# Graph layer with residual and layer norm on one core: steps of the softmax, the weights, the first load, the last rounds and the last scatters rearranged

## The diff under test

In `schedule()`, `after()` hands out softmax phases as before, and one more hand-out (`middle()`) comes in each round ahead of `e(6, z)`; the list of phases has one more empty place, behind phase 8. In the rounds after the last chunk was gathered (`late`), the two dense steps at the end of the round with four normalisations become one step near the round's start and one at its end, each with two normalisations, one right behind the step and one more. Mh is made as C·ETA·D plus a scaled product instead of by subtract, scale and add; its first part no longer waits for a matmul. The head weights are loaded ahead of U, and their exponential stands ahead of the copies of the product. The load of block 0 stands ahead of that of the edge sources, and block 2 waits until block 0 is in. The last chunk's four scatters each wait for a count of their own.

```diff
@@ schedule()
+        def middle():
+            if mid:
+                order.extend(mid.pop(0))
+
         def after():
             normalise(1)
-            if mid:
-                order.extend(mid.pop(0))
+            middle()
...
-        last = p - 1
+        last, late = p - 1, i > CHUNKS
...
         dense(); q(0); after(); q(11, last)
+        if late:
+            d(1, 1); normalise(1)
         q(1); e(0); after(); q(12, last)
...
-        dense(); e(6, z); after(); q(6)
+        dense(); middle(); e(6, z); after(); q(6)
...
             mid = [[("M", g, 1), ("M", g, 2)], [],
-                   [("M", g, 3), ("M", g, 4)], [], [("M", g, 5), ("M", g, 6)], [], [("M", g, 7)], [("M", g, 8)],
+                   [("M", g, 3), ("M", g, 4)], [], [("M", g, 5), ("M", g, 6)], [], [("M", g, 7)], [("M", g, 8)], [],
                    [("M", g, 9), ("M", g, 10)], [], [("M", g, 11), ("M", g, 12)], [("M", g, 13), ("T", g * GC)]]
         dense(); after(); q(7); q(8); q(9)
-        if i > CHUNKS:
-            d(2, 2)
+        if late:
+            d(1, 1); normalise(1)
         e(3); after(); q(10)
@@ sync
-            sp.dma_start(src_i[:Q, :], src.rearrange("(q c) -> q c", q=Q)).then_inc(s_in, 16)
-            sp.wait_ge(u_in, 16 * HALVES)
...
+            load_x(0)
+            sp.dma_start(src_i[:Q, :], src.rearrange("(q c) -> q c", q=Q)).then_inc(s_in, 16)
+            sp.wait_ge(u_in, 16 * HALVES)
             for it in ORDER:
-                if it[0] == "L":
+                if it[0] == "L" and it[1] > 0:
+                    if it[1] == 2:
+                        sp.wait_ge(x_in[PLACES[0][0]], 16)
                     load_x(it[1])
@@ gpsimd
-                need = pool.value_load(need_i[0:1, i:i + 1], min_val=1, max_val=NBLOCKS)
-                pool.wait_ge(dense_done, need)
-                pool.sem_inc(gate, 1)
+                tiles_need = [pool.value_load(need_i[0:1, i + u:i + u + 1], min_val=1, max_val=NBLOCKS)
+                              for u in range(CT if i == CHUNKS - 1 else 1)]
                 for u in range(CT):
                     t = i * CT + u
+                    if u < len(tiles_need):
+                        pool.wait_ge(dense_done, tiles_need[u])
+                        pool.sem_inc(gate, 1)
@@ tensor
-            pe.wait_ge(w_act, 2)
+            pe.wait_ge(w_act, 3)
...
-            pe.wait_ge(w_dve, 15)
+            pe.wait_ge(w_dve, 14)
...
-            pe.wait_ge(w_dve, 17)
...
             def x_gradient(n):
                 y = Y["D", n]
+                if n == 0:
+                    pe.wait_ge(w_dve, 16)
@@ scalar
+            act.dma_start(hw[:, :], head_w.rearrange("(a k) -> a k", a=1).to_broadcast([P, K])).then_inc(h_in, 16)
             for h in range(HALVES):
                 act.dma_start(U_sb[:, h, :].rearrange("p (k r) -> p k r", k=K),
                               U[:, h * P:(h + 1) * P, :].rearrange("k p r -> p k r")).then_inc(u_in, 16)
-            act.dma_start(hw[:, :], head_w.rearrange("(a k) -> a k", a=1).to_broadcast([P, K])).then_inc(h_in, 16)
+            act.wait_ge(w_dve, 2)
+            act.activation(hw[:, :], hw[:, :], ACT.Exp, bias=hwm[:, :], accum_out=hws[:, :]).then_inc(w_act, 1)
             for a in range(HALVES):
                 act.wait_ge(w_pe, 1 + a)
-                act.activation(DtD[:, a, :], ps[4 + a][:, 0:D], ACT.Copy).then_inc(w_act, 1)
-            act.wait_ge(w_dve, 2)
-            act.activation(hw[:, :], hw[:, :], ACT.Exp, bias=hwm[:, :], accum_out=hws[:, :]).then_inc(w_act, 1)
+                act.activation(DtD[:, a, :], ps[4 + a][:, 0:D], ACT.Copy, scale=-C * ETA).then_inc(w_act, 1)
@@ vector
-            dve.wait_ge(w_act, 3)
+            dve.wait_ge(d_in, 16 * HALVES)
+            dve.tensor_scalar(Mh[:, :, :].rearrange("p h d -> p (h d)"), D_sb[:, :, :].rearrange("p h d -> p (h d)"), C * ETA, None,
+                              ALU.mult).then_inc(w_dve, 1)
...
             for a in range(HALVES):
                 dve.wait_ge(w_pe, 3 + a)
-                dve.tensor_tensor(Mh[:, a, :], D_sb[:, a, :], ps[4 + a][:, 0:D], ALU.subtract).then_inc(w_dve, 1)
-            dve.wait_ge(w_dve, 11)
-            for a in range(HALVES):
-                dve.tensor_scalar(Mh[:, a, :], Mh[:, a, :], C * ETA, None, ALU.mult).then_inc(w_dve, 1)
+                dve.tensor_tensor(Mh[:, a, :], Mh[:, a, :], ps[4 + a][:, 0:D], ALU.add).then_inc(w_dve, 1)
...
-            dve.wait_ge(s_in, 16)
-            dve.tensor_scalar(src_sh[:Q, :], src_i[:Q, :], 8, None, ALU.arith_shift_left).then_inc(idx_step, 1)
             for a in range(HALVES):
                 dve.wait_ge(w_pe, 7 + a)
                 dve.tensor_tensor(Md[:, a, :], Mh[:, a, :], ps[4 + a][:, 0:D], ALU.add).then_inc(w_dve, 1)
+            dve.wait_ge(s_in, 16)
+            dve.tensor_scalar(src_sh[:Q, :], src_i[:Q, :], 8, None, ALU.arith_shift_left).then_inc(idx_step, 1)
```

## What the kernel has to compute

```python
ZU = jnp.einsum('nd,kdr->knr', Z, U)
zs, zd = ZU[:, src, :], ZU[:, dst, :]
logits = (zs * zd).sum(-1) / scale
seg_max = vmap(lambda l: segment_max(l, dst, N))(logits)
exp_l = jnp.exp(logits - seg_max[:, dst])
seg_sum = vmap(lambda e: segment_sum(e, dst, N))(exp_l)
alpha = exp_l / (seg_sum[:, dst] + 1e-16)
agg = vmap(lambda w_: segment_sum(w_, dst, N))(alpha[..., None] * zs)
ssa = jnp.einsum('k,knr,kdr->nd', jax.nn.softmax(head_w), agg, U)
Z_half = (1.0 - C) * Z + C * ssa
DZ = Z_half @ Dmat.T
residual = Z_half - DZ @ Dmat
grad_step = Z_half + ETA * (residual @ Dmat)
return jax.nn.relu(grad_step - ETA * LAM)      # then x = layernorm(x + this)
```

## Baseline

| | |
|---|---|
| time, median of 3 | 1420.98 us (1418.19 to 1422.32) |
| the profiled execution: its time, its span | 1416.67 us, 1414.9 us |
| PE busy | 1346.9 us (95%) |
| DVE, ACT, POOL busy | 1041.2 us (74%), 909.4 us (64%), 624.5 us (44%) |
| share of the chain that ended last: PE, DVE, DMA | 82%, 7%, 4% |
| mean granted TensorE clock | 0.987 of full speed |
| 1060 to 1200 us: PE idle; DMA engines' busy share | 14.3 of 140 us; 0.91 to 0.96 |
| 1200 to 1380 us: PE idle | 0 of 180 us |

### Profiler output for the unedited kernel

One profiled execution on the slowest core, in us unless ns is written; L12 is line 12 of the kernel. 1 busy time (PEld: TensorE's weight loads), 2 busy tenths in 40 slices (PEclk: granted clock), 3 DMA queues, 4 the chain that ended last, 5 costly groups with the idle time before them and its releaser, 6 DMA issues.

```text
span 1414.9 us, 24235 instructions
## 1 busy us (share of the span) xinstructions
PE 1346.9 (95%) x7632; PEld 1106.4 (78%) x7632; DVE 1041.2 (74%) x3444; ACT 909.4 (64%) x1861; POOL 624.5 (44%) x667
## 2 busy tenths in 40 slices
PE   7999999999999999999999999999998989999993
PEld 5877878787887877877878788787777778888883
DVE  6985655677778777787787877877788777777773
ACT  2654676666666666666666666666665657777773
POOL 5000665324343443444435434354237776566423
PEclk8999999999999999999999999999999999999997
DMA  5354876755665766657657666576568989999833
GB/s 187 149 179 150 302 253 221 240 190 199 220 237 192 236 228 226 237 208 248 233 189 250 213 222 226 194 249 219 197 231 311 386 322 417 409 399 369 292 146 147
DMA packets 93704, 343.87 MB, mean 243 GB/s; under 512 B 16877, under 2 KB 39492, under 8 KB 68744
## 3 DMA queue, kind: packets, MB, share of 16 engines
q1 hardware_dynamic: 58536, 247.71, 47.6%
q0 software_dynamic: 33840, 94.54, 19.9%
q10 hardware_dynamic: 1200, 0.07, 0.1%
HBM read 195.43 MB, written 149.84 MB: 244 GB/s over the span
## 4 chain that ended last, share of the span: by engine, by line
PE 82%; DVE 7%; DMA 4%; ACT 2%; issue 2%; SPq 1%; POOL 1%; POOLq 0%; DVEq 0%; ACTq 0%
PE bank L732 42%; PE bank L722 11%; PE bank L772 9%; PE bank L755 6%; PE bank L748 6%; PE bank L779 3%; PE bank L762 3%; DMA xs<-in_x 1%; DVE stats L1084 1%; PE bank L817 1%; DVE part_sum L1203 1%; DVE xs L1079 1%; DMA XD<-in_x,dst_idx 1%; DMA outc<-XD 1%; ACT L916 1%
## 5 line engine op out<-in xcount | busy, mean ns | idle before, releaser
L732 PE MATMUL bank<-Md,xT 128*128 128x256 f32 x3128 | 747.6, 382 | 12.0 <-ACT xT L872 12.0
L732 PEld LDWEIGHTS bank<-Md,xT 128*128 128x128 f32 x3128 | 567.9, 192 | 77.0 <-ACT xT L872 15.3
L885 ACT ACTIVATE xs<-xs,nmr,rstd 128x256 f32<-128x256 f32 x663 | 380.2, 592 | 43.8 <-DVE nmr L1103 43.8
L636 POOL DMA_INDIRECT XD<-in_x,dst_idx x196 | 189.3, 966 | 407.9 <-DMA outc<-XD 360.1
L1079 DVE SCALAR_TENSOR_TENSOR xs<-bank,xs 128x512 f32<-128x512 f32 x335 | 230.9, 689 | 187.5 <-PE bank L732 186.0
L872 ACT ACTIVATE xT<-bank 128x512 f32<-128x512 f32 x391 | 230.0, 588 | 154.7 <-PE bank L722 153.7
L629 POOL DMA_INDIRECT XS<-in_x,src_idx x196 | 193.8, 989 | 190.1 <-DVE dst_idx L1057 105.5
L1084 DVE BATCH_NORM_STATS2 stats<-xs 128x6 f32<-128x256 f32 x670 | 240.9, 401 | 0.0
L722 PE MATMUL bank<-ident,xs 128*128 128x128 f32 x1340 | 205.9, 277 | 4.0 <-DMA xs<-in_x 4.0
L722 PEld LDWEIGHTS bank<-ident,xs 128*128 128x128 f32 x1340 | 159.5, 142 | 39.3 <-issue 24.3
L772 PE MATMUL bank<-Mh,xeT 128*128 128x256 f32 x784 | 185.3, 381 | 0.0
(11 more groups left out here) (174 smaller groups left out, 1208.8 us busy)
## 6 DMA issues: line engine op xcount, KB each, us to landing
xs<-in_x SPq DMA_DIRECT2D x83, 1024.0 KB, 8.1
out<-xs SPq DMA_DIRECT2D x83, 1024.0 KB, 5.4
outc<-XD SPq DMA_DIRECT2D x39, 512.0 KB, 8.3
xeT<-in_x SPq DMA_DIRECT2D x14, 1024.0 KB, 13.8
out<-xeT SPq DMA_DIRECT2D x14, 1024.0 KB, 7.1
XS<-outc POOLq DMA_DIRECT2D x25, 512.0 KB, 10.3
BC<-tab SPq DMA_DIRECT2D x196, 64.0 KB
xeT<-outc POOLq DMA_DIRECT2D x14, 512.0 KB, 12.0
```

What stands on the lines that cost most here:

```text
L636: pool.indirect_dma_start(out=XD[:, r, u, :], out_offset=None, in_=x[:, :], in_offset=bass.IndirectOffsetOnAxis(ap=dst_idx[:, t:t + 1], ax ...
L732: mm = pe.matmul(ps[Y_BANK[y % NY]][:, u * D:(u + 1) * D], xT[n % XT][:, u, h, :], Md[:, h, :], start=h == 0, stop=h == HALVES - 1)
L885: act.activation(v, v, ACT.Identity, bias=nmr[par][:, t:t + 1], scale=rstd[par][:, t:t + 1]).then_inc(normed, 1)
```

## A guess before measuring

TensorE was taken to bound the kernel between the start and the drain; 11 + 8 + 4 = 23 us off 1421 gave 1398 us. It predicted 1399 us, 8 times in 10 within 1391 to 1409.

## Measured

Run time stayed within half a per cent, down by 0.38%.

The changed kernel takes 1414.5 us (median of 14 runs, 1407.6 to 1418.5) where the kernel before, timed beside it, takes 1419.4 us: a ratio of 0.9962 with a 95% interval of 0.9946 to 0.9978. It is faster by about 5 us, not by the 22 that I forecast, and it lies above the range. A second time on another chip the same kernel took 1412.4 us against 1418.1, ratio 0.9936 (0.9911 to 0.9961). The profiled execution took 1415.4 us with a span of 1413.6 us. The two profiled executions differ by only 1.3 us, less than the medians do. So what follows splits that 1.3 into gains and losses, and the timed runs say how much each part is worth.

The account below looks back on a forecast made before the run.

Parts of the forecast that it names:

- Softmax: TensorE's 12.9 us of waits, in 10 places, for VectorE's scan; one more slot ahead takes back 11 us.
- Start: Before the first dense step: block 0 loaded first and Md's shorter chain start it 4 to 5.5 us earlier; 4 us taken.
- Last rounds: 1060 to 1200 us: TensorE's waits for the aggregation (7.2 us) and copies of x (4.7 us); 8 of 11.9 taken back.
- some of it may return: Caveat on the 23 us sum: some may return as waits for VectorE or loads, DMA engines being full in late rounds.
- End: Last eight scatters: counts for each tile give at most 0.3 us, three more register loads cost about as much: 0.
- The way in which I had thought it might end slower: VectorE stands about 2.5 us for each of ten exponentials, TensorE lacks free banks, DMA takes the rest: 1427 us; slower 0.02.

## Review

### Why the prediction was wrong

The direction was right and the size wrong: I forecast 1399 us, from three sources of gain, 11 us in the softmax, 8 in the last rounds, 4 at the start. The kernel takes 1414.5 us against 1419.4. **The main cause of the outcome: the new places of the softmax phases, alone, give 5.2 us and not 11 (1412.6 us against 1417.8, ratio 0.9970, interval 0.9949 to 0.9992), because the wait that they remove had covered the next one of the same chain; and the new start, for which I took 4 us of gain, costs about as much instead: with it, and the new end, the same softmax places take 1417.3 us on the same chip.** What the new order of the last rounds brings isn't settled, 1.4 us by the traces and 2.5 to 8.5 us by the times: the DMA engines are full there, and a wait for their transfers takes the place of the waits that the order removes.

*Softmax: right in kind, term mis-sized, 11 forecast and 5.2 to 6.5 measured.* The step read one wait of 12.9 us, TensorE's for a scan on VectorE ahead of phase 9 of each group, and took nearly all of it as gain. It fell to 1.7 us. But TensorE now waits 4.4 us in 8 places for the running sums' row two phases later, and with the new places alone 4.8 us; the step had not looked at that link. So the two waits together fell by 6.8 us (12.9 to 6.1). From chunk 0 to chunk 40 the kernel is 6.5 us shorter (727.1 against 733.6). Phase 10 follows phase 9 in one entry of the list, and phase 11 comes one empty place later in both kernels; only the gap before phase 9 was widened.

*Start: wrong in sign, 4 us of gain forecast.* The first result of the dense part, the first residual step, ends at 28.2 us, against 25.3 in the kernel before and 23.0 in the kernel with the softmax places alone, which has the old start: a loss of 2.9 and 5.2 us. After 26 of these steps the loss is 1.5 and 4.3 us. In the times it is 4.7 us, between the kernel with the softmax places alone (1412.6 us, 1407.9 to 1418.2) and the changed kernel with its last rounds put back, which has the new start and end besides (1417.3 us, 1414.7 to 1419.8), both on one chip; the runs overlap. With only the order of the first loads put back the changed kernel takes 1410.0 us, ratio 0.9950, which its own two ratios, 0.9962 and 0.9936, enclose: so the price of that order alone shows in the traces and not in the times.

I had the first load come earlier and the chain to the folded matrix Md shorter, and the load is issued at 2.39 instead of 6.22 us. The step that failed was that the small loads would land as they did before. U, a load of 1,024 pieces of 64 bytes, landed by 6.2 us in the kernel before and at 14.6 us in the changed one. With the old order of the first loads it lands at 11.6 us, so 3 us are block 0's. With U ahead of the head weights U is in by 4.0 us, although block 0 is queued, and the head weights come at 9.67 us instead of 3.65. So the load that stands last in ScalarE's queue is the late one, at 8.9 us or more in all eight traces, and the change put U there. U is loaded in two halves, and only the second is late. These are the times from issue to landing of its two halves in the changed kernel (the least and the most of the three figures), and then with U ahead of the head weights:

```profile
DMA to landing us min/median/max: 3.1/8.0/12.9
```

```profile
DMA to landing us min/median/max: 2.6/2.7/2.8
```

In the DMA view from 5 to 12 us the small loads' queue, of 1,200 packets in all, still has this many to move, before first and then changed:

```profile
q10 hardware_dynamic: 51, 0.00, 0.4%
```

```profile
q10 hardware_dynamic: 182, 0.01, 2.3%
```

Most of U is in early in both; a last part is late, while the sync engine's queue (q1) moves large pieces. The Trainium skill, DMA: Bandwidth & Descriptors, says under Queues, rings and completion order that each DMA engine goes round the queues that have work, a packet at a time. By the same page, Why a DMA increments its semaphore by 16 and not by 1, a load counts as landed only when the last of its engines is done. The trace agrees with both in kind: U moves from 11.6 to 14.6 us by 1 MB queued beside it. But full engines are not the whole of it. With the old order of the first loads U is still as late as 11.6 us, and the same view shows the engines two thirds idle:

```profile
q1 hardware_dynamic: 351, 0.87, 31.4%
q10 hardware_dynamic: 165, 0.01, 1.6%
```

The queue q1 moves mostly the index loads there, and 31.4% of 16 engines is the work of five (an estimate from that line). The second half of U was issued at 1.22 us in the kernel before, ahead of the 0.5 MB of edge destinations at 1.64 us, and at 1.65 us in the changed one, behind them. That a few engines are kept busy by the index loads and hold the last pieces of U fits these numbers; it isn't shown, since the traces as kept don't tell the engines apart.

The wait for U then did more than shift. TensorE idled 2.7 us, and the following two groups of matmuls took 2.07 us each instead of 1.13, with a granted clock of 0.72 from 10 to 20 us against 1.00 with the old order of loads. Md was ready at 20.9 us instead of 16.1: 2.95 us by U, 1.9 by the clock. Later loads start late too: blocks 1 to 4 were issued at 14.55 us where all five had been issued at 6.22 us before, and between 40 and 200 us TensorE waited 3.5 us for a load instead of 2.0 us. By 180 us the changed kernel was 2.5 us behind.

*Last rounds: 8 us forecast, 1.4 us by the traces, 2.5 to 8.5 us by the times.* I took the waits of this stretch (7.2 us for the aggregation, 4.7 for copies of x) and turned 8 of their 11.9 us into time, although the profile had the DMA engines 91 to 96% busy there, and had put that down only as "some of it may return". The wait for the aggregation was one of order: it is 7.2 us, in 6 waits, in all three traces with the old rounds, and it is gone with the new rounds once the transfers are out of the way. The wait for x was not: it is 5.7 us in the changed kernel, and 6.2 us without the transfers. And the step from waits to time failed in the trace. From chunk 40 to the end of the rounds the kernel before takes 183.8 us, the changed one 186.5 (185.3 in its second trace) and the changed one with the old rounds 187.9. The changed kernel arrives 4.2 us early and leaves 1.5 us early. The chain of waits of the changed kernel shows on what:

```profile
1145.23 5.57 SPq L531
...
1150.85 5.91 SPq L531
...
1156.81 14.57 DMA BC<-tab
1171.40 0.70 DVE Zst L1207
```

These are loads of the tables that the aggregation reads. Single ones of 64 KB hold the sync engine's queue for over 5 us each, and the last one lands 14.6 us after its issue. VectorE waits 7.5 us for such tables in the changed kernel, 6.5 to 7.5 us in all four traces with the new rounds, and not at all in that stretch in the three with the old ones; TensorE waits 5.4 us for the aggregation behind them. TensorE asked sooner, and the tables did not come sooner. With GpSimd's read-backs and scatters held until the last chunk is normalised, the same order of rounds takes 177.7 us, TensorE is busy 190.2 us instead of 183.4 between 1000 and 1200 us, and the table wait is gone. So 8.8 us (186.5 less 177.7) stand behind the DMA traffic; held back so long, the scatters themselves make the kernel 1507 us. That is 6.1 us less than the 183.8 of the kernel before; how much of it the new order brings and how much the absent traffic isn't shown, as the old order wasn't run without it.

The times say more for the new order than the traces do: 1417.3 us without it (ratio 0.9996, interval 0.9976 to 1.0016) against ratios of 0.9962 and 0.9936 with it, from other chips, which is 4.8 to 8.5 us. On one chip the changed kernel with the old order of its first loads took 1410.0 us and the softmax places alone 1412.6 us, 2.5 us more. At the upper end the 8 us were not far off, and the misses are the softmax and the start alone. The trace without the new order is of the fastest of ten executions, so it may not show the usual one. Which of them is right stays open.

*End: nothing forecast, 0.2 us of loss.* In the changed kernel the gap before the last chunk's first scatter is 0.80 us instead of 0.58, which I put down to the three more register loads that now stand there. The counts for each tile let no scatter go earlier, since all four follow those of the chunk before:

```profile
1399.25 0.98 POOL L685 DMA_INDIRECT out<-XD,out_idx  x1 [0.30 <-issue]
1401.04 0.98 POOL L685 DMA_INDIRECT out<-XD,out_idx  x1 [0.80 <-issue]
```

The way in which I had thought it might end slower, VectorE standing 2.5 us for each exponential, did not happen: before, VectorE waited 5.1 us in 9 places for the exponential from 200 to 1000 us, and in the changed kernel this wait is no longer in its list.

### What to carry to other kernels

A wait that a profile shows in a chain of dependent steps is the first link that binds, not the price of the chain: before taking it as gain, follow the chain to the next hand-over and see how much room that one has. In a stretch where the DMA engines are over 90% busy, a wait that better order removes is not yet time won: ask which transfer the engine will wait for next, and whether that one can come sooner. And a small load of many pieces that gates the first work should stand first in its queue, and be in before anything large is queued beside it: here U came at 4 us with its queue's first place, at 11.6 us with the last, and at 14.6 us with 1 MB more beside it.

### What the runs showed that I had not expected

The same start program can end its first residual step at 25.3 or at 23.0 us (the kernel before, and it with the softmax places alone): in the second, the granted clock from 10 to 20 us was 0.96 instead of 0.74, and U was in at 8.6 instead of 6.2 us. A difference of 2 us at the start of a single trace is therefore no verdict on the order of the loads; the four profiled starts with block 0 ahead and the head weights first agree within 0.6 us (27.6, 28.0, 28.2, 28.2). And block 0, issued together with four more blocks at 11.59 us, was ready for TensorE at 16.5 us, 4.9 us later, while the five of the kernel before, issued at 6.22 us beside the index loads, let it start only at 19.04 us.
